# Four placements of small work in a two-layer decoder: gate, logits, weight products and blank products

## The diff under test

At the head, 10 blank matmuls run on a zeroed buffer before the first tile and 8 behind its turn; a square root on a constant comes first on ScalarE, and VectorE writes each tile's low part before the next tile's statistics. In the output projection the second pair's key_query is split: one head beside tile 4, one beside tile 5 (before: both beside tile 6). In groups 0 and 8 the logits of the first half run between the turn of the last tile and the wait for its low part; the turn of group 0 uses bank 4. In groups 1 and 9 the gate's late part runs on VectorE behind the first product, the first addition and the first rest, and the copies of its result on ScalarE and GpSimd stand later too.

```diff
@@ -343,8 +343,16 @@
                   + [("k0", s, h) for s in range(2) for h in range(2)])
 
         def pe_proj0(e):
+            def blank(n):
+                for i in range(n):
+                    last = e.matmul(PS[:, 3, 0:128], xn[1][:, 0:128], xn[1][:, 0:128], start=True, stop=True)
+                return last
+
+            e.wait_ge(*upon("dve_p0", "blank"))
+            blank(10)
             e.wait_ge(*upon("sp_ident"))
             ln_turn(e, "x", 0, xn[0], 4)
+            blank(8).then_inc(*done("pe_p0", "blank"))
             ln_turn(e, "x", 1, xn[1], 5)
             for b, vh in ((0, 0), (1, 0)):
                 e.wait_ge(*upon("dve_ln", "x", b, "lo"))
@@ -399,12 +407,16 @@
 
         def act_proj0(e):
             e.wait_ge(*upon("dve_p0", "eps", 2))
-            for t in range(4):
+            e.activation(rs[:, 1, 1:2], eps[:, 0:1], ACT.Sqrt)
+            ln_root(e, "x", 0)
+            ln_hi(e, "x", 0, 4)
+            round_w(e, 0)
+            ln_root(e, "x", 1)
+            ln_hi(e, "x", 1, 5)
+            for t in range(2, 4):
+                round_w(e, t - 1)
                 ln_root(e, "x", t)
-                if t:
-                    round_w(e, t - 1)
-                    ln_hi(e, "x", t - 1, 3 + t)
-            ln_hi(e, "x", 3, 7)
+                ln_hi(e, "x", t, 4 + t)
             round_w(e, 3)
             for i in range(2):
                 for t in range(4 + 2 * i, 6 + i):
@@ -435,11 +447,12 @@
         def dve_proj0(e):
             for i, v in enumerate((1e-5, 1e-6, 1e-11)):
                 e.memset(eps[:, i:i + 1], v).then_inc(*done("dve_p0", "eps", i))
+            e.memset(xn[1][:, 0:128], 0.0).then_inc(*done("dve_p0", "blank"))
             for t in range(4):
                 e.wait_ge(*upon(f"sp_x{t}"))
-                ln_front(e, "x", t, xn[t % 2][:, :], ("pe_ln", "x", t - 2) if t > 1 else None)
-                if t:
-                    ln_lo(e, "x", t - 1, 3 + t)
+                ln_front(e, "x", t, xn[t % 2][:, :], (None, ("pe_p0", "blank"), ("pe_ln", "x", 0), ("pe_ln", "x", 1))[t])
+                if t < 3:
+                    ln_lo(e, "x", t, 4 + t)
             e.wait_ge(*upon("sp_bv"))
             value0_out(e, 0)
             ln_lo(e, "x", 3, 7)
@@ -758,10 +771,11 @@
             def beside(t):
                 if t == 3:
                     yield from key_query(e, 0)
+                if t == 4:
+                    yield from key_query(e, 1, (0,))
                 if t == 5:
+                    yield from key_query(e, 1, (1,))
                     yield from token_query(e, 0)
-                if t == 6:
-                    yield from key_query(e, 1)
 
             pe_out(e, "o0", "o0", 16, "lnx", std_rows, upon("act_a0", "o", U0 - 2), skip_last=True, beside=beside)
 
@@ -777,8 +791,8 @@
                     ln_hi(e, "lnx", t - 1, t - 1)
                 if t == 2:
                     key_hi(e, 1)
-                if t in (3, 6):
-                    key_query_out(e, t // 3 - 1)
+                if t in (3, 5):
+                    key_query_out(e, t // 2 - 1)
                 if t == 5:
                     token_query_hi(e, 0)
             ln_hi(e, "lnx", NT - 1, NT - 1)
@@ -836,8 +850,8 @@
         def kbank(half, e_):
             return (5, 6, 7, 1)[2 * half + e_]
 
-        def key_query(e, hp):
-            for e_ in range(2):
+        def key_query(e, hp, heads=(0, 1)):
+            for e_ in heads:
                 k = piece["kq", 2 * hp + e_][0]
                 w = stg[k % NSTG]
                 e.wait_ge(*upon(f"sp_stg{k % NSTG}", k))
@@ -2010,18 +2024,17 @@
                     last.then_inc(*done("pe_m", "dn", G, t))
                 freed[k] = "pe_m", "dn", G, 6
 
-            def logits(it):
+            def logits(it, half):
                 if it:
                     e.wait_ge(*upon("dve_m", "sum", 7, 6))
                 else:
                     e.wait_ge(*upon("sp_sml"))
-                for half in range(2):
-                    for c in range(2):
-                        for kc in range(4):
-                            o = it * 32 + kc * 8
-                            last = e.matmul(PS[32 * kc:32 * kc + 8, 6 + half, 0:HT], M("wg")[:, o:o + 8],
-                                            half_of(XT[:, c, kc, :], half).bitcast(F), start=c == 0, stop=c == 1)
-                    last.then_inc(*done("pe_g", "rows", it, half))
+                for c in range(2):
+                    for kc in range(4):
+                        o = it * 32 + kc * 8
+                        last = e.matmul(PS[32 * kc:32 * kc + 8, 6 + half, 0:HT], M("wg")[:, o:o + 8],
+                                        half_of(XT[:, c, kc, :], half).bitcast(F), start=c == 0, stop=c == 1)
+                last.then_inc(*done("pe_g", "rows", it, half))
 
             def logits_turn(it):
                 for half in range(2):
@@ -2049,10 +2062,13 @@
             for G in range(16):
                 up(G, 0)
                 if G == 0:
-                    ln_turn(e, "lne", NT - 1, RES[:, NT - 1, :], NT - 1)
+                    e.wait_ge(*upon("dve_ln", "lne", 4, "lo"))
+                    ln_turn(e, "lne", NT - 1, RES[:, NT - 1, :], 4)
+                    logits(0, 0)
                     e.wait_ge(*upon("dve_ln", "lne", NT - 1, "lo"))
                 if G == 8:
                     turn(NT - 1)
+                    logits(1, 0)
                     e.wait_ge(*upon("dve_ln", "lnm", NT - 1, "lo"))
                 if G % 8 == 2:
                     spread(G // 8)
@@ -2061,7 +2077,7 @@
                 if G % 8:
                     dn(G - 1, range(3))
                 else:
-                    logits(G // 8)
+                    logits(G // 8, 1)
                 sw(G, 1)
                 if G % 8 == 0:
                     logits_turn(G // 8)
@@ -2108,7 +2124,7 @@
             for G in range(16):
                 up(G, 0)
                 if G == 0:
-                    ln_hi(e, "lne", NT - 1, NT - 1)
+                    ln_hi(e, "lne", NT - 1, 4)
                 if G == 8:
                     hi(NT - 1)
                 if G % 8 == 2:
@@ -2122,9 +2138,6 @@
                     e.activation(bias3[:, :], M("bdn", 24), ACT.Copy).then_inc(*done("act_g", "bias"))
                 next_w(up_piece(G))
                 sw(G, 0)
-                if G % 8 == 1:
-                    e.wait_ge(*upon("dve_g", "gw", G // 8))
-                    e.activation(gw3[:, :, 0:8], gw[:, :, :], ACT.Copy).then_inc(*done("act_g", "first", G // 8))
                 if G % 8 == 0:
                     for half in range(2):
                         e.wait_ge(*upon("pe_g", "rows", G // 8, half))
@@ -2132,10 +2145,15 @@
                 sw(G, 1)
                 next_w(sw_piece(G))
                 if G % 8 == 1:
+                    e.wait_ge(*upon("dve_g", "gw", G // 8))
+                    e.activation(gw3[:, :, 0:8], gw[:, :, :], ACT.Copy).then_inc(*done("act_g", "first", G // 8))
+                if G % 8:
+                    next_w(dn_piece(G - 1))
+                if G % 8 == 1:
                     e.wait_ge(*upon("pool_g", "rest", G // 8))
                     e.activation(gw3[:, :, 16:24], gw[:, :, :], ACT.Copy).then_inc(*done("act_g", "again", G // 8))
                 if G % 8:
-                    next_w(dn_piece(G - 1))
+                    pass
                 else:
                     e.wait_ge(*upon("dve_g", "sub", G // 8))
                     e.activation(gw[:, :, :], gw[:, :, :], ACT.Exp).then_inc(*done("act_g", "exp", G // 8))
@@ -2249,7 +2267,7 @@
             for G in range(16):
                 up(G, 0)
                 if G == 0:
-                    ln_lo(e, "lne", NT - 1, NT - 1)
+                    ln_lo(e, "lne", NT - 1, 4)
                 if G == 8:
                     lo(NT - 1)
                 if G % 8 == 1:
@@ -2257,12 +2275,12 @@
                 up(G, 1)
                 if G == 0:
                     bias()
-                if G % 8 == 1:
-                    gate(G // 8, 2)
                 product(G, 0)
                 if G % 8:
                     add(G - 1, [0])
                 rest(G, 0)
+                if G % 8 == 1:
+                    gate(G // 8, 2)
                 if G % 8:
                     add(G - 1, [1, 2])
                 product(G, 1)
@@ -2288,10 +2306,10 @@
                 next_w(up_piece(G))
                 if G % 8 == 0:
                     e.wait_ge(*upon("dve_g", "eq", G // 8))
+                next_w(sw_piece(G))
                 if G % 8 == 1:
                     e.wait_ge(*upon("act_g", "first", G // 8))
                     e.tensor_tensor(gw3[:, :, 8:16], gw[:, :, :], gw3[:, :, 0:8].bitcast(F), A.subtract).then_inc(*done("pool_g", "rest", G // 8))
-                next_w(sw_piece(G))
                 if G % 8:
                     next_w(dn_piece(G - 1))
                 if G == 1:
```

## What the kernel has to compute

```python
x = x + attn0(layernorm(x)); x = x + xattn0(layernorm(x)); x = x + ffn0(layernorm(x))
x = x + attn1(layernorm(x)); x = x + xattn1(layernorm(x))
xt = layernorm(x)                     # input of the experts; (896, 512)
res = xt
for j in range(2):
    gate = xt @ Wg[j] + bg[j]         # (896, 8) logits
    _, ids = top_k(gate, 6)
    w = softmax(where(in_top, gate, -inf))
    h = einsum('th,nhe->nte', xt, Wup) + bup
    h = silu(einsum('nte,nef->ntf', h, Wsw) + bsw) * h
    eo = einsum('nte,neh->nth', h, Wdn) + bdn
    out = einsum('nth,tn->th', eo, w[:, :6])
    # plus two shared experts of the same shape, not weighted
    xt = res + out
# in xattn0 the query weights are products of weights, made once for each head:
#   q_r = einsum(einsum(x @ Wq, w_kc_q), W_qr)
```

## Baseline

| | |
|---|---|
| median of 3 runs | 1678.25 us |
| profiled execution's own time | 1680.23 us |
| its span | 1678.4 us |
| TensorE busy | 1602.4 us, 95% |
| VectorE, ScalarE, GpSimd busy | 991.4, 730.2, 508.6 us |
| group 1: TensorE's wait for the first addition (L2220), ending 1291.91 us | 1.75 us |
| group 9: the same (L2227), ending 1503.69 us | 1.76 us |
| head: product after product, until 14.9 us / after it | 0.21 / 0.12 us |
| head: first matmul | 6.83 us |
| first rest of a weight piece on GpSimd (L301), start and length | 8.89, 2.35 us |
| second one | 12.19, 2.37 us |

### One profiled run, no edit

How to read it: one execution, slowest core, us unless ns; L and a number is a source line. 1 busy time by engine, 2 the same in 40 slices (tenths; PEclk the granted TensorE clock), 3 DMA queues, 4 the chain that set the end, 5 groups by cost and what they waited for, 6 DMA issues and landing times.

```text
span 1678.4 us, 24116 instructions
## 1 busy us (share of the span) xinstructions
PE 1602.4 (95%) x9668; PEld 1329.3 (79%) x9668; DVE 991.4 (59%) x1658; ACT 730.2 (44%) x1221; POOL 508.6 (30%) x335
## 2 busy tenths in 40 slices
PE   7999999999899999989999989999889999999998
PEld 6897667778688888867889987787677888878887
DVE  5555663455676675487758748244757455554555
ACT  2113664223577765666611146422635334353442
POOL 3875542520100002331117734111611432212321
PEclk9999999999999999999999999999999999999999
DMA  4110003134312004410001110110001111111111
GB/s 164 53 61 28 2 2 130 39 99 130 106 53 64 13 1 161 156 38 1 1 1 63 50 39 1 44 43 32 21 14 44 51 53 55 51 45 51 51 57 44
DMA packets 28578, 88.49 MB, mean 53 GB/s; under 512 B 4154, under 2 KB 4282, under 8 KB 28215
## 3 DMA queue, kind: packets, MB, share of 16 engines
q1 hardware_dynamic: 28468, 86.96, 15.6%
HBM read 85.11 MB, written 1.84 MB: 52 GB/s over the span
## 4 chain that ended last, share of the span: by engine, by line
PE 85%; DVE 8%; ACT 4%; issue 1%; POOL 0%; DMA 0%; ACTq 0%; DVEq 0%
PE PS L255 18%; PE PS L257 17%; PE PS L256 17%; PE PS L260 6%; PE PS L1026 5%; PE PS L1044 4%; PE PS L1376 3%; PE PS L932 3%; PE PS L1391 2%; PE PS L542 2%; PE PS L566 1%; PE PS L1623 1%; PE PS L1611 1%; PE PS L532 1%; DVE sm L1645 1%
## 5 line engine op out<-in xcount | busy, mean ns | idle before, releaser
L301 POOL TENSOR_TENSOR HL<-stg,HL 128x1024 fp32r<-128x1024 f32 (+2 forms) x111 | 244.0, 2201 | 824.2 <-ACT HL L296 803.8
L255 PE MATMUL PS<-XT,HL 128*128 128x448 f32 x608 | 225.3, 371 | 7.5 <-DVE XT L336 5.3
L257 PE MATMUL PS<-XT,HL 128*128 128x448 f32 x608 | 223.5, 368 | 0.0
L256 PE MATMUL PS<-XT,HL 128*128 128x448 f32 x608 | 223.5, 368 | 0.0
L296 ACT ACTIVATE HL<-stg 128x1024 fp32r<-128x1024 f32 (+2 forms) x111 | 104.2, 943 | 217.8 <-PE PS L257 202.5
L255 PE MATMUL PS<-HL,XT 128*128 128x512 f32 (+1 forms) x380 | 138.6, 365 | 3.7 <-DVE rs L316 1.6
L257 PE MATMUL PS<-HL,XT 128*128 128x512 f32 (+1 forms) x380 | 135.4, 356 | 0.0
L256 PE MATMUL PS<-HL,XT 128*128 128x512 f32 (+1 forms) x380 | 135.3, 356 | 0.0
L255 PEld LDWEIGHTS PS<-XT,HL 128*128 128x128 f32 x608 | 115.0, 189 | 19.1 <-DVE XT L336 6.0
L256 PEld LDWEIGHTS PS<-XT,HL 128*128 128x128 f32 x608 | 115.0, 189 | 9.7
L257 PEld LDWEIGHTS PS<-XT,HL 128*128 128x128 f32 x608 | 114.9, 189 | 9.8
(11 more groups left out here) (283 smaller groups left out, 3603.2 us busy)
## 6 DMA issues: line engine op xcount, KB each, us to landing
stg<-in_wst SPq DMA_DIRECT2D x87, 512.0 KB, 3.5
stg<-in_wst SPq DMA_DIRECT2D x16, 352.0 KB, 3.1
stg<-in_wst SPq DMA_DIRECT2D x16, 320.0 KB, 3.8
wsum<-in_wfc SPq DMA_DIRECT2D x8, 512.0 KB, 4.1
wsum<-in_wpj SPq DMA_DIRECT2D x8, 512.0 KB, 3.6
raw<-in_wfc SPq DMA_DIRECT2D x8, 512.0 KB, 6.7
stg<-in_wst SPq DMA_DIRECT2D x16, 256.0 KB, 2.6
raw<-in_wpj SPq DMA_DIRECT2D x7, 512.0 KB, 7.0
```

The lines of the kernel that those rows point to most:

```text
L255: e.matmul(out, lh, rh, start=start, stop=False)
L256: e.matmul(out, lh, rl, start=False, stop=False)
L257: return e.matmul(out, ll, rh, start=False, stop=stop)
L301: e.tensor_tensor(slot(k)[:, 1, 0:n], stg[k % NSTG][:, 0:n], slot(k)[:, 0, 0:n].bitcast(F), A.subtract).then_inc(*done("pool_w", k))
```

## On the chip

New time over old: 0.9979, so close to no change.

| | before | after |
|---|---|---|
| median | 1679.03 us (20 runs) | 1676.88 us (20 runs) |
| lowest to highest | 1677.41 to 1682.80 us | 1671.81 to 1679.07 us |
| profiled execution, own time / span | 1680.23 / 1678.4 us | 1674.48 / 1672.7 us |

The ratio is 0.9979 with a 95% interval of 0.9970 to 0.9987: a gain of 3.5 us, between 2.2 and 5.0. The forecast was 7.4 us. The span of the profiled execution became 5.7 us shorter, and that execution is one of the quicker ones, so what its trace shows must be held against the 20 times.

The account below looks back on a forecast made before the run. The prediction took TensorE to bound the kernel where the change acts. Logits 3.1, gate 2.8, second pair 0.2 and head 1.3 us summed to 7.4 us, giving likeliest 1670.9 us, range 1667.5 to 1673.8 us.

Parts of the forecast that it names:

- What bounds the kernel: Where the change acts, TensorE bounds the kernel, busy for 95% of the span; every term is an idle stretch of it.
- Half the logits laid behind the last tile's turn: Groups 0 and 8: half the logits' products fill TensorE's waits of 1.61 and 1.66 us for VectorE's low part; 3.1 us gained.
- Gate behind the first product: Groups 1 and 9: moving the gate's late part cuts 1.4 us of TensorE's wait for the first addition each round; 2.8 us.
- Second pair of weight products split between tiles 4 and 5: Output projection: the 1.95 us wait at 355.29 goes, a new one of about 1.7 us comes in tile 4; net 0.2 us.
- Head (blank products, early square root, each tile's low part before the next tile's statistics): Kernel start: earlier first root and perhaps earlier fast pace, mostly taken back; 1.3 us gained, carried to the wait at 39.71.
- the way to a slower kernel: Serial head tiles lengthen the slow pace by 4 us, tile 4's wait spreads, gate stalls additions: 1680 us; slower 0.02.
- a small risk behind the wait near 40 us: Behind the wait at 39.71 us the slow pace may end sooner or later, by an amount similar to 1.3 us.

## Looking back

### Why the prediction was right about the experts and wrong about the sum

**What bounds the kernel: right.** TensorE was said to set the time in every stretch that the change touches. Cutting four of its waits in the experts was the only thing that measurably paid.

**Half the logits laid behind the last tile's turn, 3.1 us: the mechanism right, the size somewhat too large.** TensorE idled 1.61 us in group 0 and 1.66 us in group 8 behind the last tile's turn; after the change half the logits (1.69 us) fill each. In round 0 a new wait of 0.33 us for ScalarE's copy of the second half takes a part back, which the forecast did not count. By the starts of ScalarE's weight roundings, which both traces share, this part is worth 0.9 and 1.5 us, 2.4 instead of 3.1.

**Gate behind the first product, 2.8 us: right.** TensorE's wait for the first addition fell from 1.75 to 0.41 us in group 1 and from 1.76 to 0.41 in group 9: 1.34 and 1.35 us, where 1.4 each was forecast. The gate's part did hide behind the second swiglu product. The forecast did not see why the gate's part was in the way: its first weighting took 2.22 us beside a GpSimd weight piece, and takes 0.22 us in its new place, where there is none. An estimate from these rows: without that meeting the gate's part would have ended near 1288.0 us in its old place, before the first swiglu value was ready (about 1288.6), and would have cost TensorE nothing. No run tried that. With logits and gate alone on the old kernel the time was 1673.55 us against 1679.43, 5.9 us less; the forecast for the two was 5.9. That match is in part luck, since the trace of that kernel and the four other traces with this part show 5.1 to 5.3 us for it.

**Second pair of weight products split between tiles 4 and 5, 0.2 us: the exchange of waits was right.** The wait of 1.95 us for the first pair's result went and one of 1.66 us appeared in tile 4, where 1.7 was forecast. With this move alone the ratio was 0.9999 (0.9988 to 1.0010). A small gain of that size cannot be told from none.

**Head (blank products, early square root, each tile's low part before the next tile's statistics), 1.3 us: wrong, this step failed.** The square root of the first tile did come 1.1 us earlier. The forecast then had the second weight piece still ready near 14.6 us and counted 1.3 us as what was left. In fact GpSimd finished that piece at 15.8 us instead of 14.6, and the fourth weight rounding and TensorE's wait behind the first norm came 2.1 us later (41.79 against 39.71 us). The tiles follow each other 5.0 us apart instead of 3.3. About 0.9 of these 1.7 us is what was missed altogether: a tile's normalised rows are now written while GpSimd works on a weight piece, and take 1.47 to 1.50 us instead of 0.55; they end just after GpSimd does (11.08 against 10.80 us). The other 0.8 us is VectorE's serial tiles, which the forecast named only as the way to a slower kernel. With the order of before put back and the blanks kept, the rows take 0.55 us again and the delay of the fourth rounding falls from 2.1 to 0.3 us; that removes both causes at once. The Trainium skill, page "SBUF — State Buffer", section "SBUF: two separate sides", has GpSimd share a pair of ports with the VectorE instructions that work in a two-port mode or read two inputs from SBUF, and whichever starts first holds the pair for its whole instruction. The trace agrees, since the 0.55 us instruction starts 1.15 us into the GpSimd one of 2.34 us and ends 0.28 us after it.

The blanks did in part what was hoped for: in the changed kernel products run 0.12 us apart from 11.75 us instead of 14.91. They gain little, for TensorE then waits 1.29 and 1.58 us for the next two tiles' rows; and in two of the four traces with blanks the granted clock fell to half again, from 12.0 to 15.5 us and from 12.6 to 16.0. With the head alone the ratio was 1.0002 (0.9991 to 1.0013): nothing, where 1.3 us was counted. That also means that the delay of 2.1 us was no loss that can be measured at the end. The head of before varies about as much from trace to trace: its fourth rounding came 0.4, 0.4 and 1.6 us later in three other kernels that leave it as it was.

**The sum, 7.4 us, and the range of 1667.5 to 1673.8: wrong.** The main cause of the measured outcome is that only the experts' part, logits and gate, pays, with 5.1 to 5.3 us in each of the five traces that have it, where 5.9 was counted. Head alone and pair alone are each within about 2 us of nothing, where 1.5 us was counted for both. With logits and gate alone the kernel took 1673.55 us (ratio 0.9962, a gain of 4.0 to 8.7 us); with the pair added 1676.72, with the head added 1675.57, with both 1676.88 (a gain of 2.2 to 5.0 us). So of the 3.9 us that are missing against the ratio's 3.5, 1.5 are head and pair and about 0.7 the experts' part; that leaves some 1.7 us.

The second thing that the forecast left out is how far executions of one kernel lie apart, and that the change could move the share of slow-clock ones. Its range reckoned with about 3 us either way, for a kernel whose 20 times lie 7 us apart. The times follow the granted clock: the seven fastest of the 20, 1671.8 to 1674.6 us, had a mean clock of 0.991 to 0.993, the nine slowest, 1677.2 to 1679.1, one of 0.987 to 0.989. Held against executions at a like clock the change is worth more than 3.5 us: those at 0.991 or more averaged 1674.1 us (9 of 20) against 1678.5 before (30 of 52), those at 0.989 or less 1678.2 (9) against 1682.8 (16), so 4.4 and 4.7 us. About 1 us of what is left therefore goes with the low clock, which the changed kernel had more often (9 of 20 against 16 of 52, which may be chance); the rest is within the interval.

Where in the kernel the clock falls can be read only in the traces. One more stretch at half clock near 727 us was seen in all four traces with the moved pair and cost each 1.3 to 1.5 us, in none of four without it. In three of those four another stretch, near 357 us, was missing, which gave about as much back. The forecast had the clock only as a small risk behind the wait near 40 us. The Trainium skill, page "TensorE: Matmul & The Clock Gate", section "What's actually happening", says that the monitor behind the clock is not reset when a kernel starts, so that the place of the change to full speed varies from run to run, by half a microsecond either way. The traces agree that it varies and show more of it: in the four with the head of before, the fast pace starts at 14.9, 15.6, 15.7 and 18.0 us. Whether the moved pair makes the low clock more frequent was not settled: 28 of 56 executions with it had a mean clock of 0.989 or less, and 21 of 82 without it, but without the pair the mean of 12 executions was 1675.1 us, of 20 with it 1676.1, a difference of about its own uncertainty.

### What to carry to other kernels

Fill a wait of the bounding engine with work that it must do anyway, read the wait's length and who ends it from the trace, and count the gain once for each round; that held here to 0.7 of 5.9 us. Before moving VectorE work, lay GpSimd's instructions beside its new place. Inside a GpSimd weight piece the normalised rows took 1.5 us instead of 0.55, and a small weighting 2.22 us instead of 0.22. Not every instruction suffers: beside the same pieces the statistics and the low part kept their 0.69 us. And time the parts of a bundle one by one: the part that pays can carry others that don't. Where executions of one kernel lie 7 us apart, a single profile can show or hide half of a forecast of 7 us by luck.

### What was not expected of the hardware

Between 54 and 133 us, in code that no kernel here changed and at a granted clock of 1.00, TensorE's products run at one of two paces. The kernel before had 377 matmul records in the stretch from 56 to 133 us, the changed kernel 387. Timeline of TensorE, before and after, three products of the same kind (the difference is small against the rounding of the rows, and shows only over many):

```profile
100.08 0.37 PE L257 MATMUL PS<-XT,HL 128*128 128x448 f32 x1
100.29 0.37 PE L255 MATMUL PS<-XT,HL 128*128 128x448 f32 x1
100.49 0.37 PE L256 MATMUL PS<-XT,HL 128*128 128x448 f32 x1
```

```profile
100.05 0.36 PE L255 MATMUL PS<-XT,HL 128*128 128x448 f32 x1
100.25 0.36 PE L256 MATMUL PS<-XT,HL 128*128 128x448 f32 x1
100.46 0.36 PE L257 MATMUL PS<-XT,HL 128*128 128x448 f32 x1
```

By the weight roundings, 9.92 us pass from one to the next in the first and 9.73 in the second, which makes 1.5 us by 133 us. The slower pace was also seen in the kernels without the head, with the old order of low parts and without the pair, the faster one in the head alone, the experts alone and the pair alone. No part of the change sorts them, and the cause was not found. It is 1.5 of the 5.7 us by which the two profiled spans differ, and nothing of it belongs to the change.

In the kernel before the profile's granted clock also reads 1.00 from 7 to 14.9 us, while products are 0.21 us apart until 14.91 us and 0.12 after. At the start the pace has to be read from the products themselves.
